# A two-layer graph network: late edge work, spread value projections, and bulk rows by accumulating transfers

**Profiler page.** One profiled execution on the slowest core, in us unless ns is written; L12 is line 12 of the kernel. 1 busy time (PEld: TensorE's weight loads), 2 busy tenths in 40 slices (PEclk: granted clock), 3 DMA queues, 4 the chain that ended last, 5 costly groups with the idle time before them and its releaser, 6 DMA issues.

```text
span 848.8 us, 11661 instructions
## 1 busy us (share of the span) xinstructions
PE 660.3 (78%) x3638; PEld 538.2 (63%) x3638; DVE 595.5 (70%) x1483; ACT 372.2 (44%) x745; POOL 611.1 (72%) x474
## 2 busy tenths in 40 slices
PE   1567586775676919889898989899668999999960
PEld 0345354554454618768787878788557888888840
DVE  6566685778776737768777787774898666559930
ACT  0644354555554308646576657574123322322100
POOL 5777777777777148778788878785760567767885
PEclk9968998898887968999999999999879999999985
DMA  6778988888889464978989888898860966766772
GB/s 187 217 206 244 306 242 256 272 261 255 262 255 303 158 207 141 318 298 289 328 286 331 290 311 284 327 312 317 316 218 21 151 114 140 145 141 155 155 152 73
DMA packets 104090, 196.20 MB, mean 231 GB/s; under 512 B 26330, under 2 KB 75149, under 8 KB 104030
## 3 DMA queue, kind: packets, MB, share of 16 engines
q1 hardware_dynamic: 60818, 134.96, 47.8%
q0 software_dynamic: 31808, 49.13, 23.6%
q10 hardware_dynamic: 11404, 11.36, 3.9%
HBM read 133.16 MB, written 77.47 MB: 248 GB/s over the span
## 4 chain that ended last, share of the span: by engine, by line
POOL 34%; PE 24%; issue 20%; DMA 11%; DVE 8%; ACT 1%; POOLq 0%; SPq 0%; DVEq 0%; ACTq 0%
PE bank L956 21%; POOL store L428 9%; POOL bulk L278 8%; POOL x_ring L435 8%; POOL store L443 6%; DMA bulk<-in_x 4%; POOL out_x L491 3%; PE bank L960 3%; DMA store<-in_x,src_gather 2%; DMA x_rows<-x_ring 2%; DMA x_ring<-patch_rows 1%; DVE aT L753 1%; DVE stage L888 1%; DVE store L936 1%; DVE store L942 1%
## 5 line engine op out<-in xcount | busy, mean ns | idle before, releaser
L278 POOL TENSOR_TENSOR bulk<-bulk,bo_all 128x1536 f32<-128x1536 f32 x44 | 156.0, 3551 | 36.7 <-DMA bulk<-in_x 36.3
L753 DVE TENSOR_TENSOR_SCAN aT<-flags,aT,bank 128x512 f32<-128x512 bf16 (+1 forms) x96 | 115.3, 1242 | 46.8 <-PE bank L960 46.8
L491 POOL DMA_INDIRECT out_x<-store,out_scatter x98 | 101.6, 1036 | 46.4 <-issue 25.2
L435 POOL DMA_INDIRECT x_ring<-in_x,out_scatter x98 | 108.3, 1105 | 29.9 <-issue 28.7
L428 POOL DMA_INDIRECT store<-in_x,src_gather x98 | 103.6, 1057 | 35.0 <-issue 29.6
L443 POOL DMA_INDIRECT store<-x_rows,slot_gather x98 | 103.3, 1054 | 26.7 <-issue 26.0
L714 DVE BATCH_NORM_STATS2 st<-store 128x6 f32<-128x256 f32 x196 | 68.4, 411 | 74.2 <-DMA store<-in_x,src_gather 60.3
L956 PE MATMUL bank<-W_sb,aT 128*128 128x256 f32 x392 | 101.1, 403 | 16.5 <-DVE x_ring L761 16.5
L956 PE MATMUL bank<-Wq_sb,stage 128*128 128x256 f32 x392 | 96.0, 389 | 17.8 <-ACT stage L594 17.7
L960 PE MATMUL bank<-ident,stage 128*128 128x128 f32 (+2 forms) x255 | 45.0, 339 | 73.8 <-ACT stage L540 56.1
L956 PE MATMUL bank<-Wo_sb,aT 128*128 128x256 f32 x392 | 92.8, 391 | 8.4 <-DVE store L942 8.1
(11 more groups left out here) (152 smaller groups left out, 1190.2 us busy)
## 6 DMA issues: line engine op xcount, KB each, us to landing
bulk<-in_x SPq DMA_DIRECT2D x65, 768.0 KB, 6.6
out_x<-bulk SPq DMA_DIRECT2D x65, 768.0 KB, 4.3
x_rows<-x_ring SPq DMA_DIRECT2D x24, 512.0 KB, 3.4
x_ring<-x_rows POOLq DMA_DIRECT2D x24, 512.0 KB, 7.1
x_ring<-x_rows ACTq DMA_DIRECT2D x21, 512.0 KB, 6.2
flags<-cont_b SPq DMA_DIRECT2D x48, 128.0 KB, 4.8
stage<-in_src SPq DMA_DIRECT2D x24, 196.0 KB
stage<-in_eattr SPq DMA_DIRECT2D x12, 256.0 KB
```

The costliest lines, as they stand in the source:

```text
L278: engine.tensor_tensor(v, v, bob[:, None, :].to_broadcast([P, BR, D]), ALU.add).then_inc(badd[name], 1)
L435: pool.indirect_dma_start(xrow(t), None, x, bass.IndirectOffsetOnAxis(ap=out_i[:, t:t + 1], axis=0), bounds_check=N - 1, oob_is_err=False) ...
L491: pool.indirect_dma_start(out, bass.IndirectOffsetOnAxis(ap=out_i[:, t:t + 1], axis=0), slot(t), None, bounds_check=N - 1, oob_is_err=Fals ...
L753: ins = nc.vector.tensor_tensor_scan(aT[q % 2][:, c, 0:n], flg[q % 4][:, 0:n], bank[c][:, 0:n], first, ALU.mult, ALU.add)
```

**Old kernel.**

| | before |
|---|---|
| time, median of 3 runs | 845.96 us (843.06 to 848.41) |
| profiled execution's own time | 850.64 us |
| its span | 848.8 us |
| TensorE busy (matmul) | 660.3 us, 78% |
| VectorE busy | 595.5 us, 70% |
| GpSimd busy | 611.1 us, 72% |
| ScalarE busy | 372.2 us, 44% |
| transfers | 196.20 MB, mean 231 GB/s |

**Computes.**

```python
h = relu(layernorm(x))
x1 = x + relu(segment_sum(edge_weight[:, None] * (h @ W)[src], dst))

h = relu(layernorm(x1))
Q, K, V = h @ Wq, h @ Wk, h @ Wv                      # 8 heads of 32
score = sum_per_head(Q[dst] * K[src]) / sqrt(32)
score = score + relu(efeat @ W1 + b1) @ W2 + b2       # the edge network
alpha = softmax of score over the edges of each dst
out = x1 + segment_sum(alpha * V[src], dst) @ Wo + bo
```

**Patch.**

- The edge network, the keys, the matching and the bulk units of the last three quads (22 to 24) of the first stage come after the last rows of `x1`. The table of slots is finished in two parts; overlays of quads 22 to 24 wait for the second.
- The last seven bulk units, which GpSimd added during the softmax, no longer pass through a buffer. One transfer fills their rows of the output with `bo` during the last seven quads of the second stage; then GpSimd issues a transfer that accumulates `x` onto them, from memory to memory.
- The 29 value projections (pairs) left after the softmax are spread over 22 quads of the last stage instead of two a quad.

The scratch for the patch rows moves from column 7168 to 5632 of the stage buffer.

```diff
+LATE = 2 * ((NQ - 3) // 2)
...
-        plan.setdefault(("S", 0), []).append((u, "pool"))
+        plan.setdefault(("S", 0), []).append((u, "rows"))
...
+def v_to(q):
+
+    return min(NP, V_SM + -(-(NP - V_SM) * (q + 1) // 22)) if q >= 0 else V_SM
+
+
+ROWS = [u for u in range(NU) if BY[u] == "rows"]
+BUFFERED = [u for u in range(NU) if BY[u] != "rows"]
...
+        def fill_rows(sp, k):
+
+            u = ROWS[k]
+            need(sp, s_acc[k % 8], 16 * (k // 8))
+            sp.dma_start(ob[:, u * BR * D:(u + 1) * BR * D].rearrange("p (r d) -> p r d", d=D),
+                         bob[:, None, :].to_broadcast([P, BR, D])).then_inc(s_fill[k % 8], 16)
+
+        def add_rows(pool, k):
+            u = ROWS[k]
+            pool.wait_ge(s_fill[k % 8], 16 * (k // 8 + 1))
+            pool.dma_start(ob[:, u * BR * D:(u + 1) * BR * D], xb[:, u * BR * D:(u + 1) * BR * D],
+                           accum_op=ALU.add).then_inc(s_acc[k % 8], 16)
...
-                bulk_turns(sp, ("A", q))
-
-            store_bias(NO - 1)
+                if q < LATE:
+                    bulk_turns(sp, ("A", q))
+
+            for q in range(LATE + 2, NQ):
+                load_src(q)
...
             for q in range(3):
                 load_open(sp, q)
+            for o in range(LATE // 2, NO):
+                store_bias(o)
+            for q in range(LATE, NQ):
+                bulk_turns(sp, ("A", q))
             for q in range(NQ):
                 bulk_turns(sp, ("B", q))
+                if q >= NQ - len(ROWS):
+                    fill_rows(sp, q - NQ + len(ROWS))
...
             def overlay(q):
                 if q < NQ:
+                    pool.wait_ge(s_slot, 1 if q < LATE else 2)
...
-            bulk_adds(pool, nc.gpsimd, "pool", ("S", 0))
+            for u, _ in PLAN[("S", 0)]:
+                add_rows(pool, ROWS.index(u))
...
             def add_bulk_done():
                 for i in range(NB):
-                    pool.wait_ge(bst[i], 16 * len(range(i, NU, NB)))
+                    pool.wait_ge(bst[i], 16 * len(range(i, len(BUFFERED), NB)))
+                for i in range(8):
+                    need(pool, s_acc[i], 16 * len(range(i, len(ROWS), 8)))
...
-                mlp_hid(q // 2, q % 2)
-                if q == NQ - 1 and q % 2 == 0:
-                    mlp_hid(q // 2, 1)
-            mlp_out(NO - 1)
+                if q < LATE:
+                    mlp_hid(q // 2, q % 2)
+            for o in range(LATE // 2, NO):
+                mlp_in(o)
+                mlp_hid(o, 0)
+                mlp_hid(o, 1)
+                mlp_out(o)
...
-                for p in range(V_SM + 2 * q, min(V_SM + 2 * q + 2, NP)):
+                for p in range(v_to(q - 1), v_to(q)):
                     copy_v(p)
...
+                if q == LATE:
+                    dve.wait_ge(km, pairs_to(LATE - 1))
+                    slots(0, LATE * 4, 1)
+            for p in pairs_of(NQ - 1):
+                add_x(p)
+            nodes_above(LATE)
+            for q in range(LATE, NQ):
                 if q + 1 < NQ:
                     nodes_above(q + 1)
+                for p in pairs_of(q):
+                    match(p)
+            dve.wait_ge(km, NP)
+            slots(LATE * 4, T, 2)
+            for q in range(LATE, NQ):
                 bulk_adds(dve, nc.vector, "dve", ("A", q))
...
             for p in pairs_of(NQ - 1):
                 layer0(p)
+            mlp_flip(LATE // 2)
+            for q in range(LATE, NQ):
+                for p in pairs_of(q):
+                    keys(p)
+            for o in range(LATE // 2, NO):
+                mlp_first(o, 0)
+                mlp_first(o, 1)
+                mlp_second(o)
+                if o + 1 < NO:
+                    mlp_flip(o + 1)
...
-                for p in range(V_SM + 2 * q, min(V_SM + 2 * q + 2, NP)):
+                for p in range(v_to(q - 1), v_to(q)):
                     values(p)
```

More of the change, by code:

```diff
@@ L172, in gnn_program @@
         res_row = rrow[0:1, 7 * T:8 * T]
-        patch = R[0:T, 7168:7168 + D]
+        patch = R[0:T, 5632:5632 + D]
         hd = [R[:, i * 512:(i + 1) * 512].rearrange("p (c e) -> p c e", c=NC) for i in range(2)]
@@ L246, in gnn_program @@
             "v_in_psum", "v_ready", "weighted_v", "weighted_in_psum", "attn_scanned", "wo_in_psum", "out_rows_ready"))
-        s_sc, bo_x = sem("rows_scattered"), sem("bo_in_ring")
+        s_sc, bo_x, s_fill, s_acc = sem("rows_scattered"), sem("bo_in_ring"), sems("rows_filled", 8), sems("rows_accumulated", 8)
         bld, bst = sems("bulk_loaded", NB), sems("bulk_stored", NB)
@@ L259, in load_unit @@
         def load_unit(sp, u):
-            if u < NU:
+            if u < len(BUFFERED):
                 need(sp, bst[u % NB], 16 * (u // NB))
@@ L268, in bulk_turns @@
         def bulk_turns(sp, step):
-            for u, _ in PLAN.get(step, []):
-                store_unit(sp, u)
-                load_unit(sp, u + NB - 1)
+            for u, e in PLAN.get(step, []):
+                if e != "rows":
+                    store_unit(sp, u)
+                    load_unit(sp, u + NB - 1)
+        def fill_rows(sp, k):
[8 more added lines that the diff above has]
+                           accum_op=ALU.add).then_inc(s_acc[k % 8], 16)
         def bulk_adds(eng, engine, name, step):
@@ L367, in _ @@
                 if q < NQ:
-                    load_src(q + 2)
+                    if q + 2 <= LATE + 1:
+                        load_src(q + 2)
                     load_flags(q + 2, fl_in, sca)
@@ L373, in _ @@
                     store_x1(q - 1)
-                if q % 2 == 0 and q > 0:
+                if q % 2 == 0 and 0 < q <= LATE:
                     store_bias(q // 2 - 1)
-                bulk_turns(sp, ("A", q))
-            store_bias(NO - 1)
+                if q < LATE:
+                    bulk_turns(sp, ("A", q))
+            for q in range(LATE + 2, NQ):
+                load_src(q)
             for q in range(3):
@@ L398, in _ @@
                     sp.dma_start(bias_all, bias_d.rearrange("n (g e) -> g n e", g=G)).then_inc(s_bias, 16)
-            bulk_turns(sp, ("S", 0))
             sp.dma_start(tailb[:, :], x[NROW * P:N, :]).then_inc(s_tail, 16)
@@ L463, in _ @@
                 ap=patch_i[:, 0:1], axis=0)).then_inc(s_pt, 16)
-            pool.wait_ge(s_slot, 1)
             overlay(0)
@@ L552, in _ @@
             for q in range(NQ):
-                if q % 2 == 0:
+                if q % 2 == 0 and q < LATE:
                     mlp_in(q // 2)
                 messages(q + 1)
-                if q % 2 == 0 and q > 0:
+                if q % 2 == 0 and 0 < q <= LATE:
                     mlp_out(q // 2 - 1)
@@ L772, in match, with slots @@
                                       .rearrange("p (j k) -> p j k", k=P + 1)[:, :, P]).then_inc(km, 1)
+            def slots(lo, hi, part):
+                c = slice(lo, hi)
+                link(nc.vector.scalar_tensor_tensor(skipc[:, c], pm[:, c], 0.0, skipc[:, c], ALU.is_equal, ALU.mult))
+                link(nc.vector.scalar_tensor_tensor(pm[:, c], taub[:, c], -float(P + 1), pm[:, c], ALU.add, ALU.add))
+                nc.vector.tensor_tensor(slot_i[:, c], pm[:, c], skipc[:, c], ALU.add).then_inc(s_slot, 1)
             stats_a(0)
@@ L787, in _ @@
                 pair_x = pairs_of(q - 1) if q > 0 else []
-                pair_m = pairs_of(q)
+                pair_m = pairs_of(q) if q < LATE else []
                 for i in range(2):
@@ L795, in _ @@
                     rstd_a(q + 2)
+                if q + 1 < LATE:
+                    nodes_above(q + 1)
+                if q < LATE:
+                    bulk_adds(dve, nc.vector, "dve", ("A", q))
+                if q == LATE:
[5 more added lines that the diff above has]
+            for q in range(LATE, NQ):
                 if q + 1 < NQ:
                     nodes_above(q + 1)
-                bulk_adds(dve, nc.vector, "dve", ("A", q))
[L799 to L805, removed]
+                for p in pairs_of(q):
[3 more added lines that the diff above has]
+            for q in range(LATE, NQ):
+                bulk_adds(dve, nc.vector, "dve", ("A", q))
             def stats_b(q, half):
@@ L1043, in _ @@
             for q in range(NQ):
-                if q % 2 == 0:
+                if q % 2 == 0 and q < LATE:
                     mlp_flip(q // 2)
                 flip(q, lambda t: hm[t % 8], hw, 1, sca, tA)
-                if q % 2 == 0 and q > 0:
+                if q % 2 == 0 and 0 < q <= LATE:
                     mlp_second(q // 2 - 1)
                 pair_w = pairs_of(q - 1) if q > 0 else []
-                pair_k = pairs_of(q)
+                pair_k = pairs_of(q) if q < LATE else []
                 for i in range(2):
@@ L1055, in _ @@
                         keys(pair_k[i])
[L1056 to L1060, removed]
+                if q < LATE:
+                    mlp_first(q // 2, q % 2)
             for p in pairs_of(NQ - 1):
                 layer0(p)
```

(2 more changed lines are left out.)

**After the run.** Run time went down by 4.0%.

The changed kernel is faster: ratio 0.960 (95% interval 0.9565 to 0.9634) of the kernel before, 811.1 to 815.4 us in three executions against 843.1 to 848.4 us in four.

The account below looks back on a forecast made before the run. The prediction took the last stage to be bounded first by TensorE, then by GpSimd. From 846 us it took 17 (last stage), 8 (softmax) and 5 (end of first stage), giving 816 us, range 802 to 836.

Parts of the forecast that it names:

- Last stage: Final scatter stage: spreading value pairs cuts quads to 6.6 us, close to GpSimd's pace, some 9 us of last scatters; 17 us.
- Softmax: Softmax: accumulating transfers replace GpSimd's seven bulk adds, giving back two VectorE passes and a scan; about 8 us.
- End of the first stage: First stage's end: moving three quads' late work brings last x1 rows about 8 us forward; 5 us counted, for ScalarE's late network.
- The strongest counter-argument: Before the first scatter: fills and accumulating transfers crowd queues, 40 us more, about 856 us; chance of slower overall 0.06.

**Why the prediction was right, and where its terms were off.**

The direction, the size (30 us forecast, 33.8 us measured) and the three mechanisms were right. The kernel became faster by 4% because three waits were removed: GpSimd's for VectorE's adds in the last stage, VectorE's for GpSimd's adds in the softmax, and the second stage's for the last rows of `x1`. In the traces each is worth 9 to 13 us. With any one of them put back alone the kernel took 819.6 to 824.6 us against the changed kernel's 812.5 us (4 to 12 us more; the low figures come from ratios to the kernel before in the same set of runs). The sum was better than its terms: one was too large and two too small, and that these errors cancel is luck.

- **Last stage: 17 us forecast, 13.4 us between the first and the last scatter, 11.8 us from the end of the softmax to the end of the kernel.** That fewer value projections a quad would speed up the quads and keep GpSimd fed was right. TensorE takes 6.05 or 7.78 us a quad, as computed (6.6 us in the mean), and GpSimd's waits for VectorE's adds fell from 21.3 to 5.1 us. The step that failed is the end: the forecast left GpSimd some 9 us of scatters behind the last quads, and it took 23 us. GpSimd needs 6.7 us a quad (four scatters at about 1.35 us and a load of 1.4 us), never gains on TensorE, and loses ground in the light quads at the end. Its own 160.8 us from first to last scatter set the end; the five traces with the projections spread have 160.6 to 160.8 us. With the projections alone put back at two pairs a quad the stretch was 172.9 us and the kernel 821.7 us, 9.2 us more than the changed kernel beside it. The forecast also misread the trace before: it let GpSimd work alone for 44 us after VectorE's last add at 798 us, but VectorE's adds go on to 828.6 us. GpSimd set the pace there all the same, for three of these late adds waited for loads of `x1` that GpSimd issues between its scatters (the adds of the trace before; then the wait in us, and how often):

```profile
L942 DVE TENSOR_TENSOR store<-bank,x_ring x49: 673/682/692, 666.1 to 828.6; 128x512 f32<-128x512 f32 x49
its engine sat idle before it (us, times) until:
  DMA x_ring<-x_rows: 10.6, 3
```

- **Softmax: 8 us forecast, 12.2 us measured.** VectorE was held up by GpSimd's adds, not by transfers. With the adds back alone, the softmax went from 47.1 to 59.0 us and the kernel to 823.4 us; with seven adds on idle buffers, which load and store nothing, to 832.1 us, with passes of 1.09 us taking 4.1 to 4.2 us again. The forecast was short because it counted a scan and two passes (9 us by its own figures, of which it took 8): in the trace before, two scans, two passes, a copy and a small scaling were each lengthened, by 16 us together, of which 4 us were lost again in waits for TensorE and ScalarE. What I worked out for the undisturbed pass, 1.1 us, is what it took; the scan that I took for undisturbed (2.41 us) was itself held up a little, by GpSimd's add of the last rows, and takes 2.0 us after the change. The Trainium skill (SBUF — State Buffer, Who interferes with whom) says that a VectorE instruction with two inputs in SBUF and a GpSimd instruction that reads SBUF take turns, and that the second to issue is blocked until the first ends. The trace before agrees: the lengthening of a pass, 3.1 us, is close to the length of an add, 3.4 us, and the pass that starts at 626.6 us, just behind the start of an add that runs from 626.5 to 629.9 us, ends at 630.8 us, 0.9 us after the add, where an undisturbed pass takes 1.09 us.
- **End of the first stage: 5 us forecast, 4 to 7 us by time and 10 us in the trace.** With the edge network, keys, matching and bulk of the last three quads back in line the last addition to x1 starts at 294.7 us instead of 284.9 us and the kernel takes 819.6 us. That the move brings the last rows about 8 us forward was nearly right (9.8 us). The 3 us that I took off for ScalarE finishing the late network first are in the trace: the second stage's first statistics are ready at 300.9 us, its square root starts at 305.3 us, right after the network's last output. But where the second stage ends no loss is seen: from the last addition to `x1` to the last score reduction it takes 295.8 to 299.6 us in the five traces with the late work and 295.8 and 297.1 us in the two without.
- **The strongest counter-argument did not occur.** The fills and accumulating transfers were to hold the first scatter back, which waits for all of them: the bulk units cover every row of the output, and the scatters overwrite those of nodes with edges. After the change GpSimd issues them from 581 to 589 us; a window and GpSimd's first scatter:

```profile
620.00:630.00 10.00, 8.14 (x44) 6.90 (x43) 8.48 (x6) 5.44 (x8) 0.19 (x1) 0.98 0.00 0
```

```profile
641.56 1.11 POOL L526 DMA_INDIRECT out_x<-store,out_scatter  x1 [2.65 <-DVE store L996]
```

The transfer share is 0.00 well before the first scatter, which waits for VectorE, not for them. They had all landed by 620 us, and GpSimd was free again before it was needed.

Of the 39.4 us between the two traces, 5.8 us are chance: two executions with the same first stage had their last addition to x1 at 300.5 and 294.7 us, and the profiled execution before took 850.6 us, 4.7 us above the median.

**What to carry to other kernels.**

Two engines that read the same memory may take turns by whole instructions, as VectorE and GpSimd did here: look for passes that are longer by the length of the other engine's instruction, and move the work of the engine off the chain to a transfer or out of that stretch. Where an engine with a fixed price per item ends the kernel, take its item price times the number of items from its first item (here 97 scatters at 1.35 us and 21 loads at 1.4 us make 160 of the 160.8 us up to the start of the last scatter); a faster feed helps only as far as it removes waits in front of it. Work that nothing needs soon belongs behind the last store that the next stage waits for, and its price there is read where the next stage ends, not where it starts.

**What the runs showed of the hardware that was not expected.**

- Among the VectorE instructions lengthened beside GpSimd's adds were copies of 1x104 elements: two of them took 3.53 us before and 0.37 us after. A small operand was no protection, and neither was a single input in SBUF.
- VectorE can hold GpSimd up as well: two adds in a row beside two scans and a pass in the trace before took 5.0 and 5.2 us, 10.16 us together, where others take 3.42 us each.
- The late edge network ran at the lower clock. TensorE's granted clock fell from 1.00 to 0.50 (1.2 GHz) between 288 and 289 us, as a pause from 288.3 to 291.4 us began (it was busy for 1.7 of the 5 us from 285 to 290 us), and rose to 1.00 again at 312 us, with TensorE busy throughout from 310 us on; four matmuls of 64x512 took 2.08 us there and 1.13 us at 263 us. By the lengths of the second stage above, it cost nothing that shows there.
- Seven accumulating transfers from memory to memory, 768 KB each, took GpSimd 0.8 to 0.9 us apiece to issue, against 3.4 us for the add that each replaces; they landed after 21.8 us (median).
